# New static orders on all engines from the second convolution on, in a deformable attention block followed by a second attention block

## The diff under test

No matmul, copy or vector operation of the computation is added or left out, but for two warm-up matmuls. What changes:

- TensorE: `move_half(1)` behind the whole first convolution, `coord_half(0)` directly behind it, `fold_keys` after that. The second convolution is cut at 7, 10 and 16 shifts. `key_half` is split in keys and `values_half`, `residual_bias` in two. `fold_second` goes to bank 5 and stands behind `transpose_scores(2)`. `z_transpose` is split in z and `zhat_transpose`, `project_qk` in `project_q` and `project_k`, and the second block runs two images side by side.
- ScalarE: the copies of the query fold and of the bias columns come ahead of the Gelu load, `tanh_half(1)` ahead of the Exp load, `hats_half` is split and mixed with `exp_tile`. It takes over the second samples and the even rows of the second values from VectorE.
- VectorE: its steps are split and reordered, and it copies att for tiles 6 and 7 (`att_copy`).
- Bank 7, later bank 0, holds the deviations of the group means (`dev_bank`), so that the first mean waits for z tile 7 no more.

The core of the diff; of the lists of calls a few lines stand for all:

```diff
+        V_ACT = 3
+        ATT_ACT = 6
+        def dev_bank(n):
+            return bank[(7, 0)[n]]
...
+            def sample_out():
+                act.wait_ge(s["interp_mm"], G)
+                act.copy(sampled[:, G:B, :].rearrange("p b t -> p (b t)"), bank[0][:, 0:G * PIX]).then_inc(s["sampled_a"], 1)
...
-                act.copy(w_vo[:, :], bank[0][:, 0:C]).then_inc(s["w_vo_ok"], 1)
+                act.copy(w_vo[:, :], bank[5][:, 0:C]).then_inc(s["w_vo_ok"], 1)
...
+            def att_copy(i):
+                dve.wait_ge(s["attt_mm"], i + 1)
+                dve.wait_ge(s["msa_mm"], i - 1)
+                dve.tensor_copy(att_t[:, i % 2], tile_bank(i)[:, ATT_T]).then_inc(s["attt_v"], 1)
...
             def fold_second():
                 pe.wait_ge(s["late_in"], 16)
-                pe.wait_ge(s["tanh_ok"], G)
-                mm(bank[0][:, 0:C], w("wv1T"), w("wo1"))
+                pe.wait_ge(s["z_ok"], 1)
+                mm(bank[5][:, 0:C], w("wv1T"), w("wo1"))
...
             def out_project(i):
-                pe.wait_ge(s["attt_ok"], i + 1)
+                pe.wait_ge(*((s["attt_ok"], i + 1) if i < ATT_ACT else (s["attt_v"], i + 1 - ATT_ACT)))
...
             def gn_mean(n):
                 if n == 0:
-                    pe.wait_ge(s["z_ok"], T)
+                    pe.wait_ge(s["z_ok"], T - 1)
...
-            keep_warm(1, 2)
             gn_mean(0)
-            keep_warm(1, 2)
             gn_spread(0)
-            z_transpose(2)
-            mlp_image(2)
             z_transpose(3)
-            project_qk(0)
+            zhat_transpose(3)
+            mlp_image(2)
             mlp_image(3)
+            project_k(0)
```

More of the change, by code:

```diff
@@ L413, in _, with fold_kv_out, fold_q_out, fold_columns_out @@
-            hats_half(1)
+            def fold_kv_out():
+                act.wait_ge(s["foldkv_mm"], 1)
+                act.copy(m_kv[:, :], bank[7][:, 0:2 * C]).then_inc(s["m_kv_ok"], 1)
+            def fold_q_out():
+                act.wait_ge(s["foldq_mm"], 1)
+                act.copy(m_q[:, :], bank[6][:, 0:C]).then_inc(s["m_q_ok"], 1)
+            def fold_columns_out():
+                for j, name in enumerate(("mq_b", "mk_b", "mv_b")):
+                    act.activation(cols[:, j:j + 1], bank[6][:, C + j:C + j + 1], ACT.Identity,
+                                   bias=w(name)).then_inc(s["cols_ok"], 1)
@@ new lines, in first_query_out, with bias_out @@
+            def first_query_out():
+                act.wait_ge(s["cols_ok"], 3)
+                act.wait_ge(s["qh_mm"], 1)
+                act.activation(qh[:, 0:512], bank[4][:, :], ACT.Identity, bias=cols[:, 0:1]).then_inc(s["qh_ok"], 1)
+            def bias_out():
+                act.wait_ge(s["msabias_mm"], 1)
+                act.copy(msa_bias[:, :], bank[6][:, 0:C]).then_inc(s["msabias_ok"], 1)
+                act.activation(mlp_col[:, :], bank[6][:, C:C + 1], ACT.Identity, bias=w("mlp_b")).then_inc(s["mlpcol_ok"], 1)
@@ L502, in exp_image @@
                     act.wait_ge(s["p1t1_mm"], b - 1)
-                for t in range(S):
+                for t in tiles:
                     act.activation(p1[:, b % 2, t], bank[5 + b % 2][:, t * HW:(t + 1) * HW], ACT.Exp,
@@ L509, in probs_image @@
                     probs_out(act.copy, act, b, t)
+            fold_q_out()
+            phases_out(0)
+            fold_columns_out()
+            act.activation(scratch[:, 1:2], eps[:, :], ACT.Gelu)
+            gelu_half(0)
+            phases_out(1)
+            tanh_half(0)
+            fold_kv_out()
+            abs_half(0)
+            hats_half(0)
+            first_query_out()
+            gelu_half(1)
+            value_half(act.copy, act, 1, 0, s["v_odd"])
+            bias_out()
+            tanh_half(1)
+            act.activation(scratch[:, 2:3], eps[:, :], ACT.Exp)
+            exp_tile(0)
+            abs_half(1)
+            exp_tile(1)
+            hats_half(1)
+            query_out()
+            sample_out()
+            att_tile(0)
+            key_out()
+            exp_tile(2)
+            att_tile(1)
+            fold_out()
+            value_half(act.copy, act, 1, 1, s["v_odd"])
+            value_half(act.copy, act, 0, 1, s["v_odd"])
+            exp_tile(3)
+            att_tile(2)
+            exp_tile(4)
+            att_tile(3)
+            exp_tile(5)
+            zhat_image(0)
+            att_tile(4)
+            exp_tile(6)
+            exp_tile(7)
+            act.activation(scratch[:, 3:4], eps[:, :], ACT.Gelu)
+            att_tile(5)
+            zhat_image(1)
+            zt_image(0)
+            zt_image(1)
+            gelu_image(0)
+            gelu_image(1)
+            zhat_image(2)
+            out_bias_copy()
+            zt_image(2)
+            zt_image(3)
+            gelu_image(2)
+            gelu_image(3)
             value_copy(0)
-            exp_image(0)
             value_copy(1)
-            probs_image(0)
-            exp_image(1)
-            value_copy(2)
-            probs_image(1)
-            exp_image(2)
+            exp_image(0, [0])
+            exp_image(0, [1])
+            exp_image(1, [0])
+            exp_image(1, [1])
+            probs_image(0, [0])
+            probs_image(0, [1])
+            value_copy(2)
+            probs_image(1, [1])
+            probs_image(1, [0])
+            exp_image(2, [0])
+            exp_image(2, [1])
+            exp_image(3, [0])
+            probs_image(2, [0])
+            exp_image(3, [1])
             value_copy(3)
-            probs_image(2, [0])
-            exp_image(3)
             probs_image(3, [0])
@@ L820, in _ @@
             x1_image(2)
+            x1_image(3)
             gn_stats(2)
[L822 removed]
             gn_stats(3)
@@ new lines, in _ @@
+            residual_row()
+            score_tile(1)
+            coord_half(1)
+            transpose_scores(0)
+            query_half(1)
+            score_tile(2)
+            transpose_scores(1)
+            value_tile(0)
+            value_tile(1)
+            sample_half(1)
+            score_tile(3)
+            att_transpose(0)
+            key_half(1)
+            values_half(1)
+            out_project(0)
+            att_transpose(1)
+            transpose_scores(2)
+            fold_second()
@@ new lines, in _ @@
+            score_tile(4)
+            out_project(1)
+            value_tile(2)
+            transpose_scores(3)
+            score_tile(5)
+            transpose_scores(4)
+            att_transpose(2)
+            value_tile(3)
+            out_project(2)
+            score_tile(6)
+            transpose_scores(5)
+            att_transpose(3)
+            value_tile(4)
+            out_project(3)
+            score_tile(7)
+            transpose_scores(6)
+            att_transpose(4)
+            value_tile(5)
```

436 lines of the change are left out of this document (201 added, 235 removed).

## The program it belongs to

```python
# block 1 (x_ln = layernorm(x))
q = x_ln @ wq + bq
o = gelu(depthwise_conv7x7_stride2(q, dw_w) + dw_b)      # 16x16 -> 8x8
offsets = conv1x1(o, pw_w)                               # 128 -> 2 channels
grid = (refs + tanh(offsets)) scaled to pixels
interp = bilinear_sample(x, grid)                        # 64 places, zeros outside
v = k = interp @ wv + bv
qh, kh, vh = heads(q @ mq_w + mq_b), heads(k @ mk_w + mk_b), heads(v @ mv_w + mv_b)
att = softmax(qh kh^T) vh
z = att @ mo_w + mo_b + x
x1 = gelu(layernorm(z) @ mlp_w + mlp_b) + z
# block 2
g = groupnorm(x1) * gn_gamma + gn_beta
q, k, v = (g @ wq + bq) / sqrt(C), g @ wk + bk, g @ wv + bv
out = softmax(q k^T) v @ wo + bo + x1
```

## Where the time went without the edit

| | us |
|---|---|
| median of 3 runs | 79.2 (79.15 to 80.45) |
| the profiled execution | 79.02 |
| its span, from first to last instruction | 77.2 |
| TensorE busy | 67.7 |
| VectorE busy | 48.2 |
| ScalarE busy | 36.0 |
| GpSimd busy | 20.0 |

### One profiled run, no edit

How to read it: one execution, slowest core, us unless ns; L and a number is a source line. 1 busy time by engine, 2 the same in 40 slices (tenths; PEclk the granted TensorE clock), 3 DMA queues, 4 the chain that set the end, 5 groups by cost and what they waited for, 6 DMA issues and landing times.

```text
span 77.2 us, 2036 instructions
## 1 busy us (share of the span) xinstructions
PE 67.7 (88%) x776; PEld 54.0 (70%) x776; DVE 48.2 (62%) x168; ACT 36.0 (47%) x90; POOL 20.0 (26%) x32
## 2 busy tenths in 40 slices
PE   4969699998999999997999898979786999998860
PEld 2327499973787588976988696837666859996740
DVE  0476623207344789749899836579659695868480
ACT  6112395168218478551331897750556048263600
POOL 5008999900000009160045034204200300000000
PEclk9999999999999999999999999999999999999999
DMA  0888970000000000000000000000000000020112
GB/s 7 228 284 126 305 299 14 0 8 0 0 8 0 0 0 4 8 0 0 0 0 0 13 0 0 0 0 0 0 0 0 0 0 0 13 68 8 59 48 88
DMA packets 3051, 3.07 MB, mean 40 GB/s; under 512 B 225, under 2 KB 2657, under 8 KB 3042
## 3 DMA queue, kind: packets, MB, share of 16 engines
q1 hardware_dynamic: 3042, 2.95, 13.0%
HBM read 2.42 MB, written 0.52 MB: 38 GB/s over the span
## 4 chain that ended last, share of the span: by engine, by line
PE 72%; DVE 11%; issue 4%; DMA 4%; ACT 4%; SPq 1%; DVEq 0%
PE bank L851 40%; PE score L851 21%; PE bank L1027 5%; DMA pack_early<-early 4%; DVE s_sub L626 2%; PE bank L1042 1%; PE score L1206 1%; DVE q_conv L533 1%; SPq L262 1%; PE bank L1206 1%; DVE gst L687 1%; DVE x_t L677 1%; DVE smax L619 1%; PE bank L1066 1%; DVE att L642 1%
## 5 line engine op out<-in xcount | busy, mean ns | idle before, releaser
L435 ACT ACTIVATE p_t<-bank 128x512 f32<-128x512 f32 x8 | 4.8, 597 | 7.8 <-PE bank L1027 7.8
L851 PE MATMUL bank<-v_blk,p_t 128*128 128x34 f32 x64 | 7.9, 269 | 0.0
L851 PEld LDWEIGHTS bank<-v_blk,p_t 128*128 128x128 f32 x64 | 7.9, 193 | 0.1
L619 DVE TENSOR_REDUCE smax<-score 128x8 f32<-128x512 f32 x8 | 5.5, 688 | 3.6 <-PE score L851 3.5
L851 PE MATMUL bank<-q_ph,wd 128*32 128x112 f32 (+5 forms) x256 | 6.7, 249 | 0.0
L331 POOL TENSOR_TENSOR zrs<-zve,neg_half 128x2 f32<-128x2 f32 x4 | 2.8, 708 | 14.4 <-DVE zve L662 14.4
L851 PE MATMUL score<-warm 128*128 128x512 bf16 x14 | 5.2, 496 | 1.0 <-POOL warm L284 1.0
L851 PEld LDWEIGHTS bank<-q_ph,wd 128*32 128x32 f32 x256 | 5.5, 109 | 0.5
L318 POOL TENSOR_TENSOR x_res<-x_st,msa_bias 128x1024 f32<-128x1024 f32 x1 | 2.4, 2365 | 13.5 <-DVE bilin L594 13.5
L626 DVE TENSOR_TENSOR s_sub<-score,smax 128x512 f32<-128x512 f32 x8 | 5.5, 682 | 0.1
L295 POOL TENSOR_TENSOR wd<-pack_early 128x512 f32<-128x512 f32 x4 | 4.1, 1046 | 4.3 <-DVE x_hat L556 4.3
(11 more groups left out here) (184 smaller groups left out, 161.4 us busy)
## 6 DMA issues: line engine op xcount, KB each, us to landing
x_st<-x SPq DMA_DIRECT2D x1, 512.0 KB, 6.8
pack_late<-late SPq DMA_DIRECT2D x1, 448.0 KB, 7.4
out<-y SPq DMA_DIRECT2D x3, 128.0 KB, 1.7
pack_fold<-fold SPq DMA_DIRECT2D x1, 320.0 KB, 4.0
pack_mid<-mid SPq DMA_DIRECT2D x1, 258.0 KB, 5.8
x_hw<-x SPq DMA_DIRECT2D x2, 128.0 KB, 2.1
x_hw<-x SPq DMA_DIRECT2D x1, 256.0 KB, 3.0
pack_early<-early SPq DMA_DIRECT2D x1, 184.0 KB, 3.1
```

What stands on the lines that cost most here:

```text
L435: act.activation(p_t[:, i % 2].rearrange("p j q -> p (j q)"), tile_bank(i)[:, :], ACT.Exp).then_inc(s["exp_ok"], 1)
L619: dve.tensor_reduce(smax[:, i % 2].rearrange("p (j e) -> p j e", e=2), scores, AX.X, ALU.max).then_inc(s["smax_ok"], 1)
L851: return pe.matmul(o, l, r_, start=start, stop=stop, **k)
```

## Expected

The prediction took TensorE's own work and its waits at stage handovers as the bound. Gains of 0.4 + 0.7 + 1.4 + 2.1 + 0.6 = 5.2 us off 79.0 gave 73.8 us, range 72.4 to 76.4.

## Timing with the edit

New time over old: 0.923, so faster.

| | before | changed |
|---|---|---|
| median, us | 79.83 (79.15 to 82.7, 4 runs) | 72.97 (72.78 to 73.75, 4 runs) |
| the profiled execution, us | 79.02 | 72.98 |
| its span, us | 77.2 | 71.2 |
| TensorE busy, us | 67.7 | 65.6 |

The ratio of the executions at full clock is 0.923, with a 95% interval of 0.912 to 0.935: 6.0 us less between the two profiled executions. The forecast was 73.8, with a range of 72.4 to 76.4. Executions of the same kernel differ in the clock that TensorE was granted (of the kernel before, 80.45 and 82.7 stand against 79.15 and 79.2), so I give the clock, its mean over the span, beside a time wherever it matters, and compare executions at full clock unless a sentence says otherwise.

The account below looks back on a forecast made before the run.

Parts of the forecast that it names:

- The lead: Running count through the kernel of how much earlier TensorE has done the same work; forecast to reach 5.2 us.
- First sampling: Up to the first sampling: earlier coordinates and more shifts beforehand remove TensorE's 0.37 wait; gain 0.4 us.
- Attention tiles: Second sampling and first score tiles: earlier Tanh and moved second-block fold free TensorE's waits; lead rises 0.4 to 1.1 us.
- The waits for x_res: Attention tiles: the first z on VectorE, ahead of tile 3's subtraction, needs GpSimd's x_res; at most 0.2 us lost.
- Loop and turn: Attention loop and turn to the MLP: reorder priced at nothing, turn waits removed; gain 1.4 us, lead 2.5.
- Group norm: Group norm: MLP 2 and 3 first, other work filling waits, warm-ups gone; gain 2.1 us, lead 4.6.
- 1.1 together: Group norm: waits expected to remain before first mean, spread, MLP 3 and around the first key projection; 1.1 us.
- Second attention: Second attention: pairing images removes late waits for y and the last values; gain 0.6 us, lead 5.2.
- The slower rival, the clock: Without warm-ups between first mean and spread, TensorE falls to 1.2 GHz: +14, about 85 us; chance 0.03.
- Table loads: Each Tanh in the Gelu set needs a load, putting 1.28 us on the second sampling's path: 75.1; chance 0.02.
- Waits that only move: Engines queue behind single late producers, 0.6 us more at each of four places: 76.2 us; chance 0.2.
- No difference: VectorE sets the real pace, so only the sampling and Exp gain of 1.1 stays: 77.9 us; chance 0.06.

Follow-up runs that it names:

- coords_behind: Changed kernel with the second phase move back inside the first convolution and the key fold ahead of the coordinates on TensorE; median 73.30 us.
- tanh_behind: Changed kernel with the second Tanh put back behind the Exp table load; median 72.95 us.
- early_old: Changed kernel with the old order of all engines up to the last score transposes, new order from there on; median 74.89 us.
- att_on_act: Changed kernel with the last two att_t copies back on ScalarE instead of VectorE; median 72.82 us.
- mlp_behind_warm: Changed kernel with MLP 2 and 3 back behind the projections of image 0, plus three warm-up matmuls in the wait there; median 74.81 us.
- dev_shared: Changed kernel with one bank for both sets of group-norm deviations; median 72.70 us.
- tail_old: Changed kernel with the old order of the second attention, one image after the other; median 74.16 us.
- before_nowarm: The kernel before without its two warm-up matmuls, nothing else changed; median 81.34 us, mean clock 0.957 to 0.975.
- late_old: Changed kernel with the old order of all engines from the last score transposes to the end, warm-ups included; median 77.96 us, 77.5 at full clock.
- mlp_behind: Changed kernel with MLP 2 and 3 back behind the projections of image 0, no warm-ups added; median 76.37 us at clock 0.977.
- both_behind: Changed kernel with the second Tanh back behind the Exp table load and the query fold copy behind the first phase copy; median 72.63 us.
- warm_back: Changed kernel with two warm-up matmuls put back at the first group mean; median 73.91 us, 73.05 at full clock.

## Looking back

### Why the prediction was right, and where not

**The whole.** The gains were where the prediction looked for them, in the handovers between stages, and the waits that it feared came smaller or not at all. The lead, counted by equal work, was 0.3 at the first sampling (0.4 forecast), 1.4 at the scores of tile 5 (1.1), 2.5 at the first row transposes (2.5), 5.0 at the second mean (4.6) and 6.0 at the last y (5.2). So the terms came out at 0.3, 1.1, 1.1, 2.5 and 1.0, where 0.4, 0.7, 1.4, 2.1 and 0.6 stand in the sum. That the forecast is only 0.8 us too high owes something to one term that was too large against three that were too small.

**First sampling, 0.4.** Right in kind, and in size as far as can be told: PE comes at 19.18 and doesn't wait. That is 0.07 later than before on the clock, with two more shifts done (0.36), hence 0.3, and the inputs came late in this trace; coords_behind gives back 0.53 in its trace. The step's clock times were off: the coordinates started at 16.00, not 15.51. The convolution began 0.28 later, its inputs having come later, and from there to the coordinates it took 4.02 where it had taken 3.81 to the keys. By the clock alone there is no lead at 19 us.

**Attention tiles, 0.7.** The term is of the waits up to the scores of tile 5 (0.21 and 0.40). These scores now come at 34.90 and not at 36.32, a lead of 1.4, so the term was 1.1. Exp starts at 26.55 (26.7 expected), and the only wait between 12 and 37 us is 0.16. Of the reasons given one is wrong: "the Tanh of half 1 comes right behind its matmuls, then the load" wins nothing, as tanh_behind shows. The other, the fold's place and bank, was not undone alone; early_old, which undoes it with the rest, has both waits back. The waits for x_res did not come: z 0 runs at 31.52 on DVE and PE has no wait there.

**Loop and turn, 1.4.** The lead at the first transposes of x_t is 2.5 (50.64 to 48.13 against the trace of before), as predicted, but in part by luck: the tiles had given 0.3 more than forecast, and this step gave 1.1 in place of 1.4, of which 0.4 up to the last score transposes (43.37 to 41.55, a lead of 1.8) and 0.7 in the turn. The loop's price was wrong, "I price the reorder at nothing": from one maximum to the next DVE now takes 2.27 and 2.26 where it took 2.35. The turn was priced at 1.4 and gave half of that.

```profile
35.53 0.68 DVE L651 TENSOR_REDUCE smax<-score 128x8 f32<-128x512 f32 x1
...
37.80 0.69 DVE L651 TENSOR_REDUCE smax<-score 128x8 f32<-128x512 f32 x1
```

The wait for att_copy, 0.1 to 0.2, can't be seen, and att_on_act, which has none, is no faster.

**Group norm, 2.1.** This term was too small. The first mean came at 49.24 (49.7 expected) and the second at 54.76, 3.9 earlier with 1.1 more work done, a lead of 5.0 where 4.6 was forecast: the term was 2.5. The mis-sized piece is the sum of new waits, "1.1 together". In the rows I find 0.07 before the first mean (0.29 from the transposes ahead, which take 0.22), 0.1 before the spread (0.83 from mean to spread, at the second set 0.72), and 0.2 in the MLPs (1.21 from 50.79 to 52.00, where the first two take 0.99), about 0.4. The reason given, Gelu 3 behind the projections, is borne out by mlp_behind_warm (1.8 us). One sentence of this step is wrong: the deviations' own bank doesn't let the first mean start before the last z tile. That tile runs at 46.39, 2.8 us ahead of the mean, in the changed kernel, and dev_shared loses nothing.

**Second attention, 0.6.** Too small as well: 1.0 between the traces (6.0 at the last y, 5.0 at the second mean), 1.2 by tail_old. The wait of the values of image 2 for y, "some 0.5", came out at 0.3 (65.98, where the next matmul could have followed the transposes at 65.70), and no printed wait shows the 0.3 for the last values or the "about 0.4 elsewhere".

**The slower rival, the clock.** Its chance of 0.03 rested on a weak argument, and its size was wrong. The argument was that PE stands still 1.04 and 0.53 in the kernel before without a warm-up and "the granted clock stays at full in all 40 slices". That holds in the one execution that I had; in 15 of 26 others the mean clock was 0.976 or less. In the traces the clock fell behind shorter waits (before_nowarm behind 0.56 and 0.31, late_old behind 0.56, with warm-ups), and of the longer ones the 1.04 of mlp_behind was followed by a fall and the 1.04 before 58.63 was not. The Trainium skill, page "TensorE: Matmul & The Clock Gate", section "A second HAM failure mode: psum-queue depth-cycling", describes a kernel in which frequent short idle times of PE between groups of matmuls bring the clock down and up again. The falls behind 0.56 and 0.31 agree with that better than with long gaps alone, but no run here separates the two. The price was not 14 us but 1 to 3, since the clock came back within 7 us. That the changed kernel stayed at full clock in its four executions without the two warm-ups goes with its shorter waits, as the text expected; what the warm-ups did in the old order stays open.

**Table loads.** Five loads, as before. In the changed kernel both Tanh run under the Gelu table, in tanh_behind the second runs under the Exp table (25.46, right behind the load), and neither has a load of its own. The Trainium skill, page "ScalarE: Activation LUTs", section "Table sets: the hidden batching unit", lists Tanh with the Exp and the sigmoid set and not with Gelu's. The Tanh under the Exp table agrees with it; both Tanh under the Gelu table in the changed kernel, with no load of their own, do not.

**The other rivals.** Waits that only move would have shown at x_res, z_shift, y and att_t: none of them has a printed wait, and the 0.3 for y is half the price. No difference would have needed a DVE whose pace doesn't shrink: it did, a little, and the handovers didn't hang on it.

### What to carry to other kernels

Count what PE does not do at the handovers between stages: here the fixed order won 6 us of 79 with the same matmuls but for two warm-ups, and the two largest parts that were undone alone, 1.8 and 1.2 us, put work that was ready ahead of work that had to wait for another engine's chain. Before a warm-up matmul is struck out or given the credit, look at the granted clock of many executions with it and without it, and at the short waits beside it too: one trace at full clock says little, and four executions with a low one are no proof either when the kernel with the warm-up falls in 15 of 26. A table load that is moved wins only if its engine was late at that place: here ScalarE waited there anyway, and moving a load of 1.28 us changed the time by 0.02.

### What the runs showed of the hardware that I had not expected

The clock of a program on one core is not the same in every execution. In the three groups of runs the kernel before had a mean granted clock of 0.976 or less in 15 of 26 executions, which took 80.3 to 83.0 us; those at 0.995 and above took 78.6 to 79.7. In the third group it was so in 10 of 12, hence its median of 81.56 there. late_old, with the old order from the turn on, had it in two of four. The changed kernel had 0.999 or 1.0 in its four, early_old 0.996 to 1.0. So a part of the change's worth, in such executions, is likely that the waits beside which the clock falls are gone; how often the changed kernel falls with more runs was not measured, but att_on_act had one execution in six at 0.976, and both_behind none in six.

There is a second kind of fall that waits don't explain. Single executions of tail_old (0.821, 87.69 us), warm_back (0.813, 85.61) and dev_shared (0.813, 85.62) were some 13 us longer. warm_back's is the one with a trace:

```profile
26.00:28.00 2.00, 1.84 (x18) 1.60 (x16) 1.75 (x4) 2.00 (x5) 0.00 (x0) 1.00 0.00 0
28.00:30.00 2.00, 2.00 (x29) 1.73 (x28) 0.77 (x5) 0.41 (x2) 1.83 (x1) 0.65 0.01 4
...
32.00:56.00 24.00, 24.00 (x130) 22.31 (x130) 12.00 (x41) 8.41 (x23) 3.80 (x6) 0.50 0.00 1
56.00:60.00 4.00, 4.00 (x20) 3.56 (x19) 2.47 (x13) 1.49 (x5) 1.43 (x3) 0.59 0.00 0
```

PE had no wait over 0.16 in the 8 us before, and it worked without a pause through some 30 us at the lower level. late_old's trace has a short fall of this kind in the same stretch, right behind the second sampling, which came back after 3.4 us (30.6 to 34.0), with no wait over 0.16 ahead of it either:

```profile
30.00:31.00 1.00, 1.00 (x17) 0.81 (x13) 0.40 (x2) 0.27 (x1) 1.00 (x1) 0.80 0.00 0
```

All four kernels have the new early order, and none of 34 executions with the old one (26 of the kernel before, four each of early_old and before_nowarm) shows the long fall. But it was three executions in 52, and none of the four of the changed kernel itself, so whether the new order has to do with it stays open.
